# One tile of rows fewer in the expert stage: 71 in place of 72

**Trace summary.** The page is one execution under the profiler, slowest core; times in us unless marked ns, Lnnn a source line. Parts: engine busy times, 40 slices in busy tenths (PEclk is TensorE's granted clock), DMA queues, the critical chain, the costliest instruction groups (busy, mean ns, idle before and its releaser), DMA issues. The chain is left out here.

```text
span 1808.8 us, 33541 instructions
## 1 busy us (share of the span) xinstructions
PE 1542.5 (85%) x10381; PEld 1072.0 (59%) x10446; DVE 1236.9 (68%) x3681; ACT 897.1 (50%) x1785; POOL 706.6 (39%) x716
## 2 busy tenths in 40 slices
PE   3989999999998998999999888399999999999600
PEld 2645555555555554555555446288888888888500
DVE  6677787778778777877877744355556655565277
ACT  1146766676676667667666672133333333333234
POOL 0111323433343344244234334135444444445468
PEclk9899999999999999999999998699999999999855
DMA  3333235325424533543443226745656565655387
GB/s 100 117 118 98 86 118 171 116 98 173 140 98 154 166 109 106 170 141 112 137 159 117 90 91 199 236 100 102 147 103 146 103 152 105 141 117 112 36 308 251
DMA packets 184525, 241.49 MB, mean 134 GB/s; under 512 B 23560, under 2 KB 155024, under 8 KB 184272
## 3 DMA queue, kind: packets, MB, share of 16 engines
q1 hardware_dynamic: 157520, 203.58, 35.2%
q0 software_dynamic: 26880, 36.33, 12.1%
HBM read 133.40 MB, written 105.91 MB: 132 GB/s over the span
## 5 line engine op out<-in xcount | busy, mean ns | idle before, releaser
L1006 ACT ACTIVATE pexp<-scT 128x512 f32<-128x512 f32 x768 | 434.9, 600 | 275.5 <-PE scT L784 238.7
L1168 DVE TENSOR_REDUCE mx<-work 128x1 f32<-128x320 f32 (+2 forms) x1024 | 499.9, 546 | 70.4 <-PE work L757 70.4
L1679 POOL DMA_INDIRECT y_rows<-rows_add,row_of x144 | 226.5, 1573 | 294.6 <-DMA y_rows<-rows_add,row_of 207.9
L757 PE MATMUL work<-w 126*128 126x320 bf16 (+4 forms) x1280 | 274.9, 298 | 33.1 <-DVE mx L1168 29.6
L784 PE MATMUL scT<-w 128*128 128x192 bf16 (+3 forms) x1472 | 258.5, 270 | 26.0 <-ACT pexp L1006 20.6
L1711 PE MATMUL h_ps<-inT,w1c 128*128 128x256 f32 x1152 | 262.2, 381 | 2.6 <-DVE inT L1763 2.6
L1724 PE MATMUL o_ps<-w,hT 128*128 x1152 | 260.5, 380 | 0.0
L1654 ACT ACTIVATE rows_add<-rows_out,row_share 128x257 f32<-128x257 f32 x144 | 65.6, 503 | 355.5 <-DVE rows_out L1779 276.5
L1711 PEld LDWEIGHTS h_ps<-inT,w1c 128*128 128x128 f32 x1152 | 220.1, 191 | 33.2 <-issue 3.8
L1724 PEld LDWEIGHTS o_ps<-w,hT 128*128 128x128 f32 x1152 | 213.9, 191 | 25.7
L784 PEld LDWEIGHTS scT<-w 128*128 128x128 bf16 x1536 | 125.1, 97 | 162.3 <-ACT pexp L1006 110.4
(11 more groups left out here) (174 smaller groups left out, 2120.8 us busy)
## 6 DMA issues: line engine op xcount, KB each, us to landing
w<-split_spill SPq DMA_DIRECT2D x384, 128.0 KB, 2.9
split_spill<-split SPq DMA_DIRECT2D x64, 384.0 KB, 3.1
rows_in<-z_rows SPq DMA_DIRECT2D x72, 265.0 KB, 4.8
y_rows<-pre SPq DMA_DIRECT2D x16, 514.0 KB, 5.8
y<-y_rows SPq DMA_DIRECT2D x16, 514.0 KB, 6.7
x_rows<-x SPq DMA_DIRECT2D x16, 512.0 KB, 2.6
abel_rows<-pre SPq DMA_DIRECT2D x16, 512.0 KB, 3.5
abel_in<-abel_rows SPq DMA_DIRECT2D x16, 512.0 KB, 4.6
```

What stands on the lines that cost most here:

```text
L757: ins = nc.tensor.matmul(out[:, at:at + hi - lo], tile(qst[par][0:K_SCORE, h, :], t), kst[par][0:K_SCORE, h, lo:hi], start=True, stop=True)
L1006: nc.scalar.activation(pexp[:, (q * GROUP + n) % NPB, :], scT[n % 2][:, :], ACT.Exp, scale=DH ** -0.5).then_inc(s_exp, 1)
L1168: emptied(nc.vector.reduce_max(mx[:, c:c + 1], bank(s, "max", b, h, t)[:, 0:n], AX_X), s, "max", b, h, t)
L1679: pool.indirect_dma_start(kept.y_rows, bass.IndirectOffsetOnAxis(ap=row_of[n][:, r:r + 1], axis=0), rows_add[n % 2][:, r, :], None, comput ...
```

**Starting point.**

- median of 3 runs: 1812.6 us (1811.93 to 1817.06)
- profiled execution, its own time: 1810.62 us
- its span: 1808.8 us
- mean granted TensorE clock: 0.956 of full
- TensorE busy: 1542.5 us (85%)
- VectorE busy: 1236.9 us (68%)
- ScalarE busy: 897.1 us (50%)
- GpSimd busy: 706.6 us (39%)
- scatters with an add into `y_rows`: 144, two for each tile

**Reference program.**

```python
x = x + layernorm(attention(layernorm(x), ...))
def ffn(x, ...):                                    # x: 8,192 tokens of 256 features
    xn = layernorm(x) * ln_gamma + ln_beta
    abel_out = gelu(xn @ abel_w + abel_b)
    logits = xn @ moe_gate_w + moe_gate_b           # 8 experts
    topw, topi = top_k(logits, 2)
    topw = softmax(topw)
    w_dense = sum(one_hot(topi, 8) * topw[..., None], axis=-2)
    h = gelu(einsum('bsd,edh->ebsh', xn, ew1) + eb1)        # hidden width 512
    eo = einsum('ebsh,ehd->ebsd', h, ew2) + eb2
    moe_out = einsum('ebsd,bse->bsd', eo, w_dense)
    for i in range(3):
        moe_out = moe_out @ expm(gens[i])
    gate = sigmoid(concatenate([abel_out, moe_out]) @ gc_w + gc_b)
    return x + abel_out * (1 - gate) + moe_out * gate
x = x + layernorm(ffn(layernorm(x), ...))
```

**Change tried.** The number of tiles is no longer rounded up to a multiple of four. With 8,192 tokens, two experts for each, eight experts and tiles of 256 rows the formula gives (2 x 8192 + 8 x 255) // 256 = 71, which was rounded up to 72. The host's constants and the table of tiles have as many columns as there are tiles, and get one column fewer.

```diff
@@ -127,7 +127,7 @@
     region = tokens + RT
     tiles = (TOPK * tokens + NE * (RT - 1)) // RT
-    return region, tiles + -tiles % 4
+    return region, tiles
@@ -175,7 +175,7 @@
         assert self.D == HEADS * DH and self.S == 8 * BLK and self.NTOK == TB
-        assert self.RTILES == 4 * self.B + 8 and self.B == 2 * HALVINGS and self.FC == 4
+        assert self.RTILES == 4 * self.B + 7 and self.B == 2 * HALVINGS and self.FC == 4
```

**Outcome.** New time over old: 0.9954, so close to no change.

With 71 tiles the kernel takes 1805.4 us as the median of 6 runs (1803.1 to 1806.76), against 1813.49 us for the kernel before on the same chip (6 runs, 1809.93 to 1817.06). The ratio is 0.9954, with a 95% interval of 0.994 to 0.9968: 8.1 us less between the medians, 8.3 us by the ratio, clear of zero. The profiled execution took 1804.71 us, with a span of 1802.9 us and a mean granted clock of 0.954.

What follows compares the result with a forecast made beforehand. TensorE was taken to bound the expert stage, with scatters setting its end: 6.9 us for the dropped last pair plus some tenths, taken as 7.2, off 1812.6 gives 1805.4 us, range 1801.5 to 1808.5.

Steps and rivals of the forecast that it cites:

- TensorE as the bound, 7.3 us for a tile: In the expert stage, TensorE is busy for all of a 100 us stretch; 41 tiles in 300 us give 7.3 us each.
- The end set by the scatters, 6.9 us: At the expert stage's end, scatter pairs wait for the landing of the pair before; dropping the last pair gives 6.9 us.
- The new last pair released by the scatter before it, and some tenths earlier: At the expert stage's end, the new last pair waits for the scatter before, not its own rows, and starts some tenths earlier.
- The sum, 7.2 us, and 1805.4 us: Whole kernel: a saving of 6.9 to 7.3 us, taken as 7.2, off 1812.6 us gives 1805.4 us.
- The final stage, which was to start earlier and nothing else: The final stage, a chain of loads and VectorE work, is untouched and only starts earlier; no size of its own.
- The way to the other side, slower accesses behind a narrower table: On-chip memory behind the table moves; accesses slow 20% on 54.86 us of VectorE, 11 us, giving 1816 us; chance slower 0.04.

**Why the prediction was right.**

**The main cause.** The 72nd tile cost its pair of scatters at the end of the stage, about 7 us, and nothing else that the runs resolve. Each pair is issued only when the pair before has landed, and the final stage waits for the last one. With all of the tile's other work kept and only its two scatters left out, the kernel took 1804.96 us against 1812.49 before (ratio 0.9958, 0.9944 to 0.9973), as fast as the changed kernel. With 71 tiles and one more pair of scatters it took 1813.49 us (ratio 1.0002, 0.9986 to 1.0017): with the pair back, the gain was gone.

**TensorE as the bound, 7.3 us for a tile: right, and still not the price by itself.** The prediction read from 41 tiles in 300 us that TensorE needs 7.3 us for a tile. After the change its last matmul ends 529.9 us after the stage's first load, in place of 537.2, exactly 7.3 less. But with the pair of scatters put back, TensorE ended 7.6 us earlier than before and the stage no earlier (552.6 against 552.7 us). TensorE sets the pace over the stage; in its last 15.5 us (552.7 - 537.2 in the profile before) it is idle, and what the final stage still waits for are the scatters.

**The end set by the scatters, 6.9 us: right.** The prediction took the distance of the last two pairs, 1710.08 - 1703.22 = 6.9 us. After the change that distance is 1705.75 - 1698.95 = 6.8 us. It is made of two issues of 1.6 us on GpSimd with 0.3 us between them, and 3.4 us in which GpSimd waits: 2.6 us until the second scatter has landed, 4.1 us after the start of its issue, and 0.8 us more until the next issue starts. On the reason for the wait, the Trainium skill, page "DMA: Bandwidth & Descriptors", section "Rules for kernel authors", says that an accumulating DMA reads its destination and writes it later, so that another write to the same bytes in between is lost, and asks to wait for the earlier DMA's semaphore. The last tiles here hold padding alone, so their scatters add into the same spare rows. The traces show the wait kept: every pair of the tail starts after idle time that ends with the landing of the pair before or with its own rows. That additions are lost without it, no run here shows, since none took the wait away.

**The new last pair released by the scatter before it, and some tenths earlier: half right.** The prediction had the 71st tile's pair, now the last, start when the pair before lands, some tenths of a us earlier than it had. The release was as foretold: GpSimd is idle for 3.37 us until the pair before has landed, and the last pair starts 5.3 us after its own rows were ready. The tenths are not in the profiled execution of the changed kernel: counted from the stage's first load, the 71st pair started 1.1 us later than before (538.4 in place of 537.3). The prediction took the pairs ahead of the last to keep step with TensorE, as they did in the profile before, where they started 0.7 us after their rows were ready. In the profile after the last pair but one started 2.3 us after its rows, so the expert stage shrank by 5.6 us and not by 7.2. With 71 tiles and the table kept at 72 columns, the same pair lagged 0.7 us, the 71st pair started 0.3 us earlier than before (537.0), and the stage shrank by 552.65 - 545.54 = 7.1 us, as foretold. With 72 tiles at the old widths and only the last two scatters left out, the lag was 2.3 us again, so it isn't the narrower table that makes it. The lag of the scatters moves this term by about 1.6 us between profiled executions, and the prediction had it as fixed.

**The sum, 7.2 us, and 1805.4 us: right, and to the tenth by luck.** The median was 1805.4 us, but single executions of this kernel lie from 1803.1 to 1806.76, and the kernel before came out at 1813.49 and not at the 1812.6 from which the 7.2 were taken off. The gain is the fairer test: 0.46% of 1813.49 by the ratio, 8.3 us, with an interval from 5.8 to 10.9 us that holds the 7.2. With 71 tiles and the table at its old width the gain was 7.4 us by the ratio (6.5 between the medians), and with four tiles fewer 28.5 us (27.6), about 7 for each.

**The final stage, which was to start earlier and nothing else: right on its work, silent on its spread.** It took 90.2 us before and 88.5 us after, but 90.4 us in the 71-tile kernel with the wide table and 92.2 us with 68 tiles. It differs by up to 3.8 us between profiled executions of the same final-stage code, which is half of the effect looked for. That is why single spans (5.9 us apart here) don't measure this change and medians are needed.

**The way to the other side, slower accesses behind a narrower table: it did not happen.** 71 tiles with the table and constants at their old width ran at 1806.02 us, ratio 0.9959 (0.9945 to 0.9973), level with the changed kernel's 0.9954 (0.994 to 0.9968); an effect of 1 or 2 us would not be seen. The 20% by which the prediction priced this way came from no row.

**What to carry to other kernels.**

Where a pipeline's last stage is a chain that waits for its own landings, price the last unit of work by that chain's distance (here 6.8 us). To price more of them by the busiest engine's step (here 7.3 us) is argued and not shown: the traces of 72 and 68 tiles give 7.4 us for each tile of the stage, but the measured times hold either price. The two were close here, so either gave the sum, and only taking them apart shows which part to shorten next. A unit that holds padding alone is worked through like a filled one, so count what the shapes can need and don't round it up: the roundup cost 7 to 8 us of 1813. For an effect of 0.4%, split the traces by stage to find the mechanism, and leave the size to medians, since stages not touched moved by more than 1 us.

**What the runs showed of the hardware.**

**The scatters are nearly a second bound of the stage.** Where a pair starts as soon as the one before has landed, the two stand mostly 6.3 to 7.0 us apart. TensorE's step is 7.35 us (its results of two tiles in the profile before start at 1674.45 and 1681.80), so a delay is made good by only some tenths of a us for each tile. Pair starts in the profile after, from the timeline:

```profile
1672.09 1.55 POOL L1679 DMA_INDIRECT y_rows<-rows_add,row_of  x1 [2.96 <-DMA y_rows<-rows_add,row_of]
...
1678.60 1.55 POOL L1679 DMA_INDIRECT y_rows<-rows_add,row_of  x1 [2.91 <-DMA y_rows<-rows_add,row_of]
...
1685.58 1.56 POOL L1679 DMA_INDIRECT y_rows<-rows_add,row_of  x1 [2.94 <-DMA y_rows<-rows_add,row_of]
...
1692.16 1.55 POOL L1679 DMA_INDIRECT y_rows<-rows_add,row_of  x1 [2.97 <-DMA y_rows<-rows_add,row_of]
```

Worked out from the timelines, the pair at 1637.77 in the profile after started 6.6 us after its rows were ready, and nine tiles later the lag was down to 2.3 us; in the profile before it went from 5.0 us at 1634.74 to 0.7 us at 1681.62. What the end of the stage costs thus depends on how late the scatters were some 70 us ahead of it.

**The scatters fall behind where SyncE loads other rows.** In each fourth step of the loop SyncE also loads two blocks of 512 rows that have nothing to do with the tiles (lines 1626 and 1627). In the profile after the last such place is:

```profile
1625.38 0.35 SPq L1626 DMA_DIRECT2D abel_in<-abel_rows  x1
...
1625.99 0.55 SPq L1627 DMA_DIRECT2D xs<-x_rows  x1
...
1628.02 1.55 POOL L1679 DMA_INDIRECT y_rows<-rows_add,row_of  x1 [3.16 <-DMA y_rows<-rows_add,row_of]
...
1637.77 1.67 POOL L1679 DMA_INDIRECT y_rows<-rows_add,row_of  x1 [5.97 <-issue]
```

These two pairs stand 9.75 us apart. From 1560 to 1640 us there are three such places in each of the profiles before and after; behind each of them one or two pairs stand 8.9 to 10.1 us from the next, and all others in that stretch 6.3 to 7.0. So the lag that decides the last pair's start is gathered there. That the loads are the cause is not shown, as no run moved or dropped them.

**From the start of an issue to landing: 3.9 us, of which 1.55 are the issue.** In the stretch from 1560 us to the end of the stage, the view of the tile `rows_add` ends, for the kernel after, with the time from issue to landing of its scatters:

```profile
DMA to landing us min/median/max: 3.7/3.9/8.1
```

A scatter moves 128 rows of 257 numbers of 4 bytes, 132 KB. The Trainium skill, page "DMA: Bandwidth & Descriptors", section "Anatomy of one DMA — SWDGE (gpsimd) path", has a fit of 2.0 us plus the bytes at 436 GB/s for a DMA issued from GpSimd, an estimate of 2.3 us for this size. The accumulating scatters took 3.7 us at the least and 3.9 us as a rule from the start of GpSimd's issue, 1.6 us more than that estimate, and the measurement decides; from the end of the issue it is 3.9 - 1.55 = 2.35 us, level with it.
